# Two-part fp32 expert FFN: one 512-column matmul for h's high part, adding gathers for the residual, and a split block 0

**Profiler page.** How to read it: one execution, slowest core, us unless ns; L and a number is a source line. 1 busy time by engine, 2 the same in 40 slices (tenths; PEclk the granted TensorE clock), 3 DMA queues, 4 the chain that set the end, 5 groups by cost and what they waited for, 6 DMA issues and landing times.

```text
span 129.6 us, 2713 instructions
## 1 busy us (share of the span) xinstructions
PE 115.4 (89%) x866; PEld 111.2 (86%) x866; DVE 96.1 (74%) x185; ACT 91.2 (70%) x180; POOL 62.0 (48%) x84
## 2 busy tenths in 40 slices
PE   6969999999979957999999999999999999994900
PEld 6757888899879957999999999999999999994800
DVE  2410006929978999999999999999999977946560
ACT  3100559169949989999999999999999867960100
POOL 4032008682079288576936747584494034202220
PEclk9999999999999999999999999999999999999995
DMA  2799999998007998996898799889863110110211
GB/s 91 273 278 309 400 402 417 411 414 323 13 3 167 396 384 197 379 384 211 303 377 297 159 351 366 235 313 386 274 208 157 48 43 5 35 40 0 51 51 48
DMA packets 15511, 29.81 MB, mean 230 GB/s; under 512 B 2240, under 2 KB 9152, under 8 KB 15488
## 3 DMA queue, kind: packets, MB, share of 16 engines
q1 hardware_dynamic: 13344, 23.84, 52.2%
q10 hardware_dynamic: 1280, 3.35, 7.6%
q0 software_dynamic: 864, 2.36, 6.1%
HBM read 27.18 MB, written 2.36 MB: 228 GB/s over the span
## 4 chain that ended last, share of the span: by engine, by line
PE 67%; DVE 11%; ACT 7%; issue 5%; DMA 3%; POOL 2%; SPq 1%; DVEq 0%; POOLq 0%; ACTq 0%
PE sums_ps L817 9%; PE sums_ps L758 9%; PE sums_ps L757 9%; PE preact L784 9%; PE preact L758 8%; PE preact L757 8%; PE preact L781 7%; PE sums_ps L810 5%; DMA xT_in<-x_columns 3%; ACT preact L491 3%; DVE wo_r L628 3%; DVE h_lo L640 2%; PE preact L737 2%; ACT h_hi L500 2%; DVE r L647 2%
## 5 line engine op out<-in xcount | busy, mean ns | idle before, releaser
L817 PE MATMUL sums_ps<-wo_r,h_lo 128*128 128x256 f32 x128 | 36.4, 285 | 5.1 <-DVE wo_r L628 5.1
L784 PE MATMUL preact<-xT_r,wi_lo 128*128 128x256 f32 x128 | 36.3, 284 | 0.0
L757 PE MATMUL sums_ps<-wo_r,h_hi 128*128 128x256 f32 x128 | 36.1, 282 | 0.0
L757 PE MATMUL preact<-xT_r,wi_hi 128*128 128x256 f32 x128 | 36.1, 282 | 0.0
L758 PE MATMUL preact<-xT_r,wi_hi 128*128 128x256 f32 x128 | 36.0, 282 | 0.0
L758 PE MATMUL sums_ps<-wo_r,h_hi 128*128 128x256 f32 x128 | 36.0, 281 | 0.0
L259 POOL DMA_INDIRECT xs<-x_rows,row_of x18 | 20.3, 1126 | 18.5 <-DMA wi_in<-w_in 8.6
L817 PEld LDWEIGHTS sums_ps<-wo_r,h_lo 128*128 128x128 f32 x128 | 24.1, 188 | 5.8 <-issue 5.8
L622 DVE TENSOR_TENSOR wi_lo<-wi_in,wi_hi 128x1024 fp32r<-128x1024 f32 x16 | 19.4, 1220 | 12.8 <-ACT wi_hi L460 12.8
L393 POOL TENSOR_SCALAR var_eps<-deviation 128x1 f32<-128x1 f32 x17 | 5.8, 342 | 39.0 <-ACT squares L508 38.9
L640 DVE TENSOR_TENSOR h_lo<-preact,h_hi 128x512 fp32r<-128x512 f32 x32 | 21.9, 684 | 3.2 <-ACT h_hi L500 3.1
(11 more groups left out here) (70 smaller groups left out, 131.2 us busy)
## 6 DMA issues: line engine op xcount, KB each, us to landing
wo_in<-w_out SPq DMA_DIRECT2D x8, 1024.0 KB, 6.3
wi_in<-w_in SPq DMA_DIRECT2D x7, 1024.0 KB, 8.4
params<-vectors SPq DMA_DIRECT2D x9, 388.0 KB, 8.6
y_rows<-xs SPq DMA_DIRECT2D x35, 64.0 KB, 2.7
xT_in<-x_columns SPq DMA_DIRECT2D x34, 64.0 KB, 6.3
wi_in<-w_in ACTq DMA_DIRECT2D x4, 512.0 KB, 5.9
wo_in<-w_out ACTq DMA_DIRECT2D x2, 512.0 KB, 5.1
xs<-x_rows,row_of POOLq DMA_INDIRECT x18, 4.3
```

Source lines behind the costliest of these rows:

```text
L757: nc.tensor.matmul(columns, weight, parts[:, 0, :], start=False, stop=False)
L784: nc.tensor.matmul(columns, wi_lo[:, t % 2, c, k, :], xT_r[:, t % 2, k, 0, :], start=(k == 0), stop=False)
L817: nc.tensor.matmul(columns, h_lo[:, t % 2, c, tokens], wo_r[:, t % 2, c, 0, :], start=(c == 0), stop=False)
```

**Timings so far.**

| what | value |
|---|---|
| time, median of 3 runs | 129.43 us (128.06, 129.43, 129.66) |
| profiled execution: span, from its first to its last record | 129.6 us; the run of 129.66 us is the one nearest to it |
| TensorE matmul busy | 115.4 us, 89% |
| VectorE busy | 96.1 us, 74% |
| ScalarE busy | 91.2 us, 70% |
| GpSimd busy | 62.0 us, 48% |
| HBM read, written | 27.18 MB, 2.36 MB |

**Task.**

```python
h = gelu(x @ Wi[e] + bi[e])          # (64, 256) @ (256, 1024), exact gelu
r = h @ Wo[e] + bo[e] + x            # (64, 1024) @ (1024, 256)
y = (r - mean(r)) * rsqrt(var(r) + 1e-12) * gamma[e] + beta[e]
```

**Modification.**

- Block 0: only the first quarter of each product stays plain fp32 (`RAW_FIRST`, `RAW_SECOND`), the rest is split. Its second product runs its four parts in the order 0, 2, 1, 3.
- Second product of blocks 1 to 8: `h_hi` meets both parts of the weight in one 512-column matmul, which writes both halves of the bank; `h_lo` adds to the second half. VectorE adds that half to the residual in an operation of its own.
- The output bias is loaded into `xs` by DMA (`bias_rows`), and the indirect gather of x adds to it. GpSimd's `residual` is gone.
- The orders of the DMA issues, and of ScalarE's and VectorE's pieces for blocks 0, 1 and the last, change. `MIN_BLOCKS` is 9, so that block 8 has no branch ahead of it on TensorE.

```diff
-    MIN_BLOCKS = E
+    MIN_BLOCKS = E + 1
+    RAW_FIRST, RAW_SECOND = 1, 2
-    WARM_UP = (5, 4, 2)
+    WARM_UP = (5, 4, 3)
...
+        def load_bo(eng, t, e):
+            if t >= X_RING:
+                eng.wait_ge(stored[t % X_RING], 4 * loads_of(t - X_RING, X_RING))
+            eng.dma_start(xs[:, t % X_RING, :, :].rearrange("p c h -> p (c h)"),
+                          bo[bass.ds(e, 1), :, :].rearrange("o p f -> (o p) f")).then_inc(bo_loaded[t % X_RING], 16)
...
         def load_x(pool, t):
-            if t >= X_RING:
-                pool.wait_ge(stored[t % X_RING], 4 * loads_of(t - X_RING, X_RING))
+            pool.wait_ge(bo_loaded[t % X_RING], loads_of(t, X_RING))
             for tile in range(2):
                 pool.indirect_dma_start(xs[:, t % X_RING, tile, :], None, xr.rearrange("o s h -> (o s) h"),
-                                        rows_of(t, tile)).then_inc(x_loaded[t % X_RING], 16)
+                                        rows_of(t, tile), compute_op=ALU.add).then_inc(x_loaded[t % X_RING], 16)
...
         @block.sync
             load_xT(sp, 0, (0, 1))
+            for i in range(2):
+                a, z = i * IC // 2, (i + 1) * IC // 2
+                sp.dma_start(wo_in[:, 0, a:z, :].rearrange("p c h -> p (c h)"), wo[0, :, a * H:z * H],
+                             max_dma_last_dim=PIECE).then_inc(first_wo_loaded[i], 16)
+            load_first_wi(sp, 1)
             load_xT(sp, 1)
-            sp.wait_ge(first_wo_loaded[0], 16)
+            load_bo(sp, 0, 0)
+            load_params(sp, 0, 0)
             load_wi(sp, 2, 2)
+            load_wo(sp, 1, 1)
             load_xT(sp, 2)
-            load_wo(sp, 1, 1)
-            load_params(sp, 0, 0)
+            load_bo(sp, 1, 1)
             load_params(sp, 1, 1)
+            load_wo(sp, 2, 2)
+            load_bo(sp, 2, 2)
             load_params(sp, 2, 2)
-            load_wo(sp, 2, 2)
...
         @block.gpsimd
-            def residual(t):
...
-                for tile in range(2):
-                    nc.gpsimd.tensor_tensor(xs[:, t % X_RING, tile, :], xs[:, t % X_RING, tile, :], row(0, t),
-                                            ALU.add).then_inc(xs_ready, 1)
...
         @block.scalar
-            for q in range(BANKS):
-                gelu(0, q)
+            wi_high(0, 0)
+            x_high(0)
+            wi_high(0, 1)
+            gelu(0, 0)
+            h_high(0, 0)
+            gelu(0, 1)
+            h_high(0, 1)
+            wo_high(0, 1)
+            gelu(0, 2)
+            h_high(0, 2)
+            gelu(0, 3)
+            h_high(0, 3)
             wi_high(1, 0)
             x_high(1)
             wi_high(1, 1)
+            wi_high(2, 0)
+            wi_high(2, 1)
+            wo_high(1, 0)
+            deviations(0, 0)
+            gelu(1, 0)
+            h_high(1, 0)
+            x_high(2)
...
         @block.vector
+            def with_low_terms(t, tile):
+                if t == 0:
+                    return xs[:, 0, tile, :]
+                nc.vector.tensor_tensor(low_terms[:, tile, :], sums_ps[:, t % 2, tile, H:2 * H], xs[:, t % X_RING, tile, :],
+                                        ALU.add).then_inc(low_added, 1)
+                dve.wait_ge(low_added, 2 * (t - 1) + tile + 1)
+                return low_terms[:, tile, :]
...
-                nc.vector.scalar_tensor_tensor(r[:, tile, :], sums_ps[:, t % 2, tile, 0:H], 1.0, xs[:, t % X_RING, tile, :],
+                rest = with_low_terms(t, tile)
+                nc.vector.scalar_tensor_tensor(r[:, tile, :], sums_ps[:, t % 2, tile, 0:H], 1.0, rest,
                                                ALU.mult, ALU.add, accum_out=total[:, tile:tile + 1]).then_inc(sums_taken, 1)
...
+            wi_low(0, 0)
+            x_low(0)
+            wi_low(0, 1)
+            h_low(0, 0)
+            h_low(0, 1)
+            wo_low(0, 1)
+            h_low(0, 2)
+            h_low(0, 3)
             wi_low(1, 0)
             x_low(1)
             wi_low(1, 1)
+            wi_low(2, 0)
+            centre(0, 0)
+            wi_low(2, 1)
+            h_low(1, 0)
+            x_low(2)
+            wo_low(1, 0)
+            centre(0, 1)
...
         @block.tensor
-                    nc.tensor.matmul(columns, h_lo[:, t % 2, c, tokens], wo_r[:, t % 2, c, 0, :], start=(c == 0), stop=False)
-                    last = add_both_parts(columns, h_hi[:, t % 2, c, tokens], wo_r[:, t % 2, c, :, :], c == IC - 1)
+                    nc.tensor.matmul(sums_ps[:, t % 2, tile, 0:2 * H], h_hi[:, t % 2, c, tokens],
+                                     wo_r[:, t % 2, c, :, :].rearrange("p two h -> p (two h)"), start=(c == 0), stop=False)
+                    last = nc.tensor.matmul(sums_ps[:, t % 2, tile, H:2 * H], h_lo[:, t % 2, c, tokens],
+                                            wo_r[:, t % 2, c, 0, :], start=False, stop=(c == IC - 1))
...
-            for part in range(4):
+            for part in FIRST_ORDER:
                 second_product(0, part)
```

More of the change, by code:

```diff
@@ L79, in expert_ffn @@
         xs = sb("xs", [P, X_RING, 2, H])
[L80 to L83, removed]
+        h_hi = sb("h_hi", [P, 2, IC, N], FP32R)
+        h_lo = sb("h_lo", [P, 2, IC, N], FP32R)
+        h_first = sb("h_first", [P, max(1, 2 * RAW_SECOND), N])
         r = sb("r", [P, 2, H])
@@ L129, in expert_ffn @@
         idx_loaded = sem("idx_loaded")
+        bo_loaded = [sem(f"bo_loaded{i}") for i in range(X_RING)]
         wi_loaded = [sem(f"wi_loaded{i}") for i in range(WI_RING)]
@@ L149, in expert_ffn @@
         wi_lo_done = sem("wi_lo_done")
-        wo_hi_done = sem("wo_hi_done")
+        wo_hi_done = [sem(f"wo_hi_done{i}") for i in range(2)]
         wo_lo_done = [sem(f"wo_lo_done{i}") for i in range(2)]
@@ L169, in expert_ffn, with wi_piece, wo_piece, wo_count @@
         block = ctx.enter_context(nc.Block())
-        def wi_piece(piece):
-            return piece * IC // 2, (piece + 1) * IC // 2
+        def wi_piece(t, piece):
+            return (2 * RAW_FIRST if t == 0 and piece == 0 else piece * IC // 2), (piece + 1) * IC // 2
         def wi_count(t, piece):
-            return 2 * (t - 1) + piece + 1
+            return 2 * t + piece + 1
+        def wo_piece(t, piece):
+            return (2 * RAW_SECOND if t == 0 and piece == 0 else piece * IC // 2), (piece + 1) * IC // 2
+        def wo_count(t, piece):
+            a, z = wo_piece(0, piece)
+            return t + (a < z)
+        FIRST_ORDER = (0, 2, 1, 3)
+        def sums_count(t, tile):
+            return 4 * t + (FIRST_ORDER.index(2 * tile + 1) if t == 0 else 2 * tile + 1) + 1
+        def h_count(t, q):
+            return q + 1 - RAW_SECOND + BANKS * t
         def flat(tile, i, chunks):
@@ L223, in load_wo @@
         def load_wo(eng, t, e):
-            if t > WO_RING:
+            if t == WO_RING:
+                eng.wait_ge(sums_part, 4)
+            if t >= WO_RING:
                 for piece in range(2):
-                    eng.wait_ge(wo_lo_done[piece], t - WO_RING)
-            if t == WO_RING or t > WO_RING and RAW_BANKS:
-                eng.wait_ge(sums_part, 4 * (t - WO_RING) + 4)
+                    eng.wait_ge(wo_lo_done[piece], wo_count(t - WO_RING, piece))
             eng.dma_start(wo_in[:, t % WO_RING, :, :].rearrange("p c h -> p (c h)"),
@@ L267, in store, with from_block @@
                     stored[t % X_RING], 16)
-        def from_block(eng, n, t, iteration, end, jump_first=False):
+        def from_block(eng, n, t, iteration, end):
             if t == MAX_BLOCKS:
                 end(t)
[L275 to L282, removed]
             else:
@@ L288, in from_block @@
                     iteration(t, t + 1)
-                    from_block(eng, n, t + 1, iteration, end, jump_first)
+                    from_block(eng, n, t + 1, iteration, end)
                     eng.nop()
@@ L296, in with_next @@
                 end(t + 1)
[L297 to L305, removed]
             else:
@@ L337, in iteration @@
                     load_xT(sp, t + 2)
+                    load_bo(sp, t + 2, e)
                     load_params(sp, t + 2, e)
@@ L355, in _ @@
             sp.wait_ge(table_ready, 1)
-            n = entry(sp, T_BLOCKS, MAX_BLOCKS, MIN_BLOCKS)
+            n = entry(sp, T_BLOCKS, MAX_BLOCKS, E)
             for t in range(1, MIN_BLOCKS - 2):
                 iteration(t, True)
-            from_block(sp, n, MIN_BLOCKS, lambda t, _: iteration(t - 2, True), end, jump_first=True)
+            from_block(sp, n, MIN_BLOCKS, lambda t, _: iteration(t - 2, True), end)
         @block.gpsimd
@@ L397, in root, with iteration @@
                                         ALU.pow).then_inc(rstd_ready, 1)
-            def iteration(t, ahead, has=True):
-                if t >= 2:
+            def iteration(t, ahead):
+                if t >= 3:
                     root(t - 2, 1)
[L402 to L405, removed]
+                root(t - 1, 0)
                 if ahead:
@@ L412, in end @@
```

(181 more changed lines are left out.)

87 lines of the change are left out of this document (38 added, 49 removed).

**Outcome.** Run time went up by 7.9%.

The changed kernel takes 139.12 us (median of 4: 138.51 to 140.79) against 129.55 us before on the same chip: ratio 1.079, interval 1.070 to 1.088. It is slower by 9.6 us. I had predicted 124.2 us, 120 to 129.

What follows compares the result with a forecast made beforehand. TensorE set the pace after a start bound by ScalarE's and VectorE's splitting; VectorE was to overtake it. From 129.4 us, gains of 5.5 and 2.5 less losses of 2.3 and 0.5 gave 124.2 us, range 120 to 129.

Steps and rivals of the forecast that it cites:

- the gains that were to pay for all this: Kernel's start and last block: 5.5 us from earlier weight parts of block 2, 2.5 us from the last block's.
- The residual arrives late for VectorE's in-order queue: 132 us.: Strongest way to no gain: VectorE limits from block 1 (7 us), late residual eats the start's gain; 132 us.
- the sum that gave 124.2 us: Whole kernel: 129.4 - 5.5 - 2.5 + 2.3 + 0.5 = 124.2 us.
- Block 2's last weight part is ready near 45 us instead of 50.6: 5.5 us gained.: Start, blocks 0 to 2: splitting most of block 0's products lets later splitting start sooner, 5.5 us gained.
- the ramp: Start of the kernel, until block 2's last weight part is ready; forecast to gain 5.5 us.
- Both second-weight parts of the last block come early: 2.5 us.: Kernel's end: the 1.15 us split at 117.15 and what stands ahead of it leave the path, 2.5 us gained.
- VectorE 11.9 us a block, TensorE 11.2.: Middle blocks: two added operations take VectorE from 10.98 to 11.9 us, overtaking TensorE, which falls from 11.44 to about 11.2.
- Loses 2.3 us in the middle, 0.5 in the tail.: Five middle blocks lose 0.45 us each, 2.3 us, to VectorE's pace; the tail's extra operation costs 0.45 us.

**Why the prediction was wrong.**

The kernel went from 129.55 to 139.12 us where 124.2 was forecast. The main cause of the loss is a wait that the adding gathers brought. A gather that adds may start only when its block's bias row is in place, and that load stood in SyncE's queue behind stores and 2 MB of weights. In the two turns that set the end it landed 9.7 and 8.6 us after its issue. GpSimd waited for it in order, and the reciprocal roots behind it held VectorE for 9.8 us in all. Issuing the bias loads one block earlier, with nothing else changed, took the kernel from 139.1 to 132.9 us. Putting the bias addition back on GpSimd took it to 133.3 us. The second cause is VectorE's extra addition per tile for the 512-column matmul: with plain gathers the kernel took 129.35 us without the matmul and 133.27 us with it, 3.9 us. Undone in the other order, the matmul gives back 2.9 us and the adding gathers 6.8: without the matmul VectorE waits 12.7 us for the roots instead of 9.8. And the gains that were to pay for all this, 8 us of the forecast, did not show in the time: with both undone, the split block 0 and the new orders alone took 129.35 us against 129.63 before.

Point by point:

- *"The residual arrives late for VectorE's in-order queue: 132 us."* This was named as the strongest way to be wrong, and it is the right place. Only VectorE's own queue and the first gather were considered. The first gather did stop VectorE, for 5.2 us. The larger part lay in GpSimd's queue, where the roots stand behind the gathers, and it is a ring: y written, store, weight loads, bias load, gathers, root, next y. This is the step that failed: the sum that gave 124.2 us has no term for the adding gathers at all, and going back to plain ones gave back 5.9 us. The prediction counted what each engine does and not what each in-order queue now waits for.
- *"Block 2's last weight part is ready near 45 us instead of 50.6: 5.5 us gained."* It came at 50.50 us in the changed kernel, and at 47.85 us with only the split block 0 and the new orders. This term failed too, by size. The estimate added up the engines' durations and left out the weight that took 11.5 us to land and the gather that took 7.3. Of the 2.7 us gained, 1.7 went to TensorE's clock, granted at 0.50 to 0.72 for 4 us after a stretch of 4 us in which TensorE was busy for 1.95. In the changed kernel VectorE's 5.2 us wait for the first gather lies ahead of that point. The parts of the change for the ramp and the last block, alone, measured 129.35 against 129.63 us, ratio 0.999.
- *"Both second-weight parts of the last block come early: 2.5 us."* They do come early. With only block 0 and the orders changed, the last block's first tile is taken up at 117.43 us against 120.22 before, 2.8 us sooner, of which the ramp explains 1.0. The last y is written at 122.76 against 125.73, but the span ends 5.6 us after that instead of 3.9, so 1.7 us are lost again. The same 5.3 to 5.6 us stand in all six kernels that carry the change. The change also turned round branches in `from_block`, so that SyncE's last part, which waits for the last stores, now stands ahead of the branch not taken and not behind it. Whether that costs the 1.7 us was not tested.
- *"VectorE 11.9 us a block, TensorE 11.2."* With GpSimd adding the bias, as before, VectorE's distance from block to block was 11.90 us, so the added operations cost the 0.9 us that was forecast. A 512-column and a 256-column matmul start 0.347 us apart against 3 x 0.119, so TensorE needs 11.3 us. With adding gathers VectorE needs only 11.4 where no root is late, because no GpSimd addition holds up one of its operations (1.75 us instead of 1.22): the gathers give 0.5 us per block, a gain I had not counted. Where it is early enough, the bias load pays for itself: 132.9 and, with the first load moved too, 131.2 us (beside 129.6 and 130.1 for the kernel before), against 133.3 with the addition on GpSimd.
- *"Loses 2.3 us in the middle, 0.5 in the tail."* Right in kind: 2.8 was forecast and 3.9 measured, with plain gathers.

On VectorE's held-up operation (1.22 us alone, 1.75 beside a GpSimd addition) the Trainium skill, SBUF — State Buffer, Who interferes with whom, says that a VectorE instruction with two SBUF inputs contends with a GpSimd instruction that reads SBUF. The trace of the kernel with plain gathers agrees: `wi_lo` reads two tiles of SBUF, and it grows. The `wo_r` operation ahead of it reads two as well, but had begun before GpSimd's addition, and kept its 1.23 us. On the bias load behind the weights, the Trainium skill, DMA: Bandwidth & Descriptors, Queues, rings and completion order, says that on each DMA engine descriptors are consumed in ring order. The trace agrees as far as it shows, with 9.70 us for 256 KB issued 3 us behind a 1 MB load.

What stays open: how much the slower issue of an adding gather (1.83 against 1.13 us) costs by itself, and how the bias load's lateness divides between its place in SyncE's order (issued 5.6 us after the y) and the 9.7 us to its landing, as one edit moved both. Putting the roots ahead of the gathers in GpSimd's queue would test the same cause from the other end, and was not run. Moving the first bias load ahead of the weights as well took away the 5.1 us wait for the first gather and gave back about 2 us. VectorE's waits for ScalarE's pieces grew by 4.0 us meanwhile, the one for block 1's second weight from 2.5 to 3.9; which of them binds was not isolated.

**What to carry to other kernels.**

Before a transfer gets a new prerequisite, write down the in-order queue that issues it and everything behind it in that queue: roots that take 0.6 us each held VectorE for 9.8 us here because they stood behind gathers that waited for a load. A small load that gates such a queue belongs one block ahead of the large ones, which gave back 6.2 us here. And when two engines are within half a microsecond of each other per block, as 10.98 and 11.44 here, saving under 0.2 us on the slower one by adding 0.9 us to the other is a loss.

**What the runs showed of the hardware.**

- An adding gather takes 1.83 us of GpSimd against 1.13 for a plain one, and three times the packets for the same bytes (2592 against 864 for 2.36 MB). The time did not follow: with the bias loads early these gathers were as good as plain ones with a GpSimd addition.
- A GpSimd addition of 128x256 holds one VectorE operation up by 0.53 us when the two overlap. The reverse is seen too: in the changed kernel `rstd` on one column takes 1.42 us where it begins during VectorE's splitting of a weight (at 45.33 us, beside the `wo_r` piece of 45.12), and 0.56 alone.
- A 512-column fp32r matmul starts 0.23 us ahead of the next matmul, two of 256 columns take 0.238: loading the weights once instead of twice saves under 5%.
